# Zero points of the down projection as rows, and the order of words, group sums and tables around it

**Profile.** How to read it: one execution, slowest core, us unless ns; L and a number is a source line. 1 busy time by engine, 2 the same in 40 slices (tenths; PEclk the granted TensorE clock), 3 DMA queues, 4 the chain that set the end, 5 groups by cost and what they waited for, 6 DMA issues and landing times.

```text
span 52.7 us, 996 instructions; the slowest of 8 cores (51.6 to 52.7 us)
## 1 busy us (share of the span) xinstructions
PE 47.9 (91%) x242; PEld 29.7 (56%) x242; DVE 33.6 (64%) x74; ACT 22.6 (43%) x45; POOL 20.9 (40%) x51
## 2 busy tenths in 40 slices
PE   1999977999999999799999999999999999999900
PEld 1779966684564756134352446154258788888500
DVE  0005377899966999869899999999297580001230
ACT  0918965442634698373293448099230004002000
POOL 3797479900278945858000963008053000000000
PEclk9999999999999999999999999999999999999999
DMA  0399699899500000000000000000000000000023
GB/s 0 65 321 141 199 333 274 295 283 348 205 6 0 19 0 0 0 0 6 0 0 0 0 0 0 0 0 0 12 0 0 0 0 0 0 0 0 0 89 110
DMA packets 1589, 3.57 MB, mean 68 GB/s; under 512 B 176, under 2 KB 816, under 8 KB 1456
## 3 DMA queue, kind: packets, MB, share of 16 engines
q1 hardware_dynamic: 1440, 3.44, 23.4%
q10 hardware_dynamic: 144, 0.07, 0.5%
HBM read 3.25 MB, written 0.26 MB: 67 GB/s over the span
## 4 chain that ended last, share of the span: by engine, by line
PE 77%; DMA 9%; DVE 4%; issue 2%; SPq 2%; DVEq 1%
PE psum L711 38%; PE psum L732 18%; DMA table_words<-tables_in 9%; PE psum L681 4%; PE psum L726 2%; PE psum L697 2%; PE psum L777 2%; PE psum L670 2%; PE psum L677 2%; PE psum L793 2%; PE psum L719 1%; DVE hot_gu L380 1%; PE psum L845 1%; SPq L249 1%; PE psum L811 1%
## 5 line engine op out<-in xcount | busy, mean ns | idle before, releaser
L711 PE MATMUL psum<-w,x2T 128*128 128x512 f32 (+2 forms) x48 | 21.6, 567 | 0.0
L711 PEld LDWEIGHTS psum<-w,x2T 128*128 128x128 f32 x48 | 8.1, 189 | 7.0 <-issue 6.2
L414 DVE SCALAR_TENSOR_TENSOR w<-words,psum 128x512 f32<-128x512 uint8 (+1 forms) x19 | 10.9, 620 | 0.9 <-PE psum L681 0.7
L732 PE MATMUL psum<-w_down,hiddenT 128*128 128x266 f32 (+1 forms) x40 | 9.5, 386 | 0.0
L732 PEld LDWEIGHTS psum<-w_down,hiddenT 128*128 128x128 f32 x40 | 7.3, 190 | 1.8 <-issue 0.7
L422 DVE SCALAR_TENSOR_TENSOR w_down<-down_words,psum 128x512 f32<-128x512 uint8 (+1 forms) x9 | 5.7, 684 | 2.1 <-PE psum L677 2.0
L569 ACT ACTIVATE pool_scales<-psum 128x512 f32<-128x512 f32 (+1 forms) x7 | 4.1, 579 | 6.1 <-PE psum L681 4.9
L273 POOL TENSOR_TENSOR w<-pool_words,pool_scales 128x512 f32<-128x512 bf16 (+1 forms) x5 | 5.5, 1099 | 2.2 <-ACT pool_scales L569 1.8
L276 POOL TENSOR_TENSOR w_down<-pool_words,pool_scales 128x512 f32<-128x512 bf16 x2 | 2.3, 1169 | 5.5 <-ACT pool_scales L569 5.5
L358 DVE BATCH_NORM_STATS2 stats<-x 128x6 f32<-128x512 f32 x2 | 1.4, 688 | 4.6 <-DMA x<-x_in 4.6
L662 PE MATMUL psum<-const-bfloat16-1.0 128*128 128x256 bf16 x14 | 3.1, 418 | 1.1 <-PEq L101 1.1
(11 more groups left out here) (118 smaller groups left out, 67.0 us busy)
## 6 DMA issues: line engine op xcount, KB each, us to landing
words<-words_in SPq DMA_DIRECT2D x2, 512.0 KB, 6.1
down_words<-down_in SPq DMA_DIRECT2D x1, 1024.0 KB, 9.5
words<-words_in SPq DMA_DIRECT2D x1, 352.0 KB, 3.9
ctx<-ctx_in SPq DMA_DIRECT2D x1, 256.0 KB, 2.7
x<-x_in SPq DMA_DIRECT2D x1, 256.0 KB, 3.0
table_words<-tables_in SPq DMA_DIRECT2D x1, 130.5 KB, 4.7
zq<-zeros_in SPq DMA_DIRECT2D x1, 128.0 KB, 3.8
out<-y SPq DMA_DIRECT2D x1, 128.0 KB, 1.8
```

Source lines behind the costliest of these rows:

```text
L414: dve.scalar_tensor_tensor(out=w_gu[c][gu][:, t, 0:WIDTH[c]], in0=byte(words[c][:, gu, :], t), scalar=-CENTRE, in1=gather_bank(n)[:, 0:WID ...
L711: mm = pe.matmul(psum[:, acc_bank[c][gu], 0:width], x2T[:, t, :], w_gu[c][gu][:, t, 0:width], start=(t == 0), stop=(t == KT - 1), skip_gro ...
L732: return pe.matmul(down_ps[half][:, 0:width], hiddenT[:, i, :] if stationary is None else stationary, w_down[:, i, at:at + width], start=( ...
```

**Starting point.**

| what | value |
|---|---|
| time, median of 3 runs | 54.44 us (53.97 to 54.51) |
| profiled execution, its own time | 54.24 us |
| profiled execution, span of the slowest core | 52.7 us |
| spans of the 8 cores | 51.6 to 52.7 us |
| TensorE (PE) busy | 47.9 us (91%) |
| VectorE (DVE) busy | 33.6 us (64%) |
| ScalarE (ACT) busy | 22.6 us (43%) |
| GpSimd (POOL) busy | 20.9 us (40%) |
| chain that ended last | PE 77%, DMA 9%, DVE 4% |
| table_words transfer, issue to landing | 4.7 us |
| first words (352 KB), issue to landing | 3.9 us |

**Reference program.**

```python
x = x + tanh(g_xattn) * attention(ctx, ctx, layernorm(x))     # softmax over one axis, 128 x 128 scores
# GPTQ 4-bit weights, gate and up [512, 1376], down [1376, 512]:
#   W[k, n] = scales[g_idx[k], n] * (w4[k, n] - (z4[g_idx[k], n] + 1))
h = silu(layernorm(x) @ Wg) * (layernorm(x) @ Wu)
x = x + tanh(g_ffn) * (h @ Wd)
```

**Modification.** The words of the first chunk are issued in two transfers, once x is there, where they were issued in one, once ctx was there. The down zero points come as ten rows (scales, words, shifts) by a transfer of their own, and VectorE makes the table rows in place, late, where TensorE turned them and ScalarE copied them; the sign moves to the copy of the hidden sums. The group sums are copied and turned ahead of gather group two, and split ahead of the weights. The down table is turned with the down picks. The two zero parts of the last chunk are multiplied together, and the gate of that chunk is made later.

```diff
@@ sync
-            sp.wait_ge(ctx_loaded, 16)
-            sp.dma_start(words[0][:, :, :], words_in[0]).then_inc(words_loaded[0], 16)
+            sp.wait_ge(x_loaded, 16)
+            for gu in range(2):
+                sp.dma_start(words[0][:, gu, :], words_in[0][:, gu, :]).then_inc(first_words_loaded[gu], 16)
             sp.dma_start(zq[:, :, :], zeros_in).then_inc(zeros_loaded, 16)
...
             sp.dma_start(down_words[:, :, :], down_in).then_inc(down_loaded, 16)
+            sp.dma_start(zero_rows[SPARE:SPARE + GD, :, :], down_rows_in).then_inc(rows_loaded, 16)
@@ gpsimd
-            pool.memset(down_zeros_to_turn[:, :, :], 0.0).then_inc(turn_cleared, 1)
+            pool.wait_ge(turn_cleared, 2)
+            pool.memset(down_weight(2)[SPARE:P], 0.0).then_inc(rows_cleared, 1)
+            pool.wait_ge(rows_cleared, 1)
...
             form(0)
-            pool.wait_ge(turn_cleared, 3)
-            pool.tensor_copy(down_zeros_to_turn[:, :, SPARE:SPARE + GD], zero_parts[:, 0, GU_COLS:COLS].rearrange("p (b g) -> p b g", g=GD)).then_inc(down_zeros_placed, 1)
             form(1)
@@ vector
+            widen_sums()
             dve.wait_ge(valued, 1)
             dve.tensor_tensor(x2[:, :], x2_ps, x[:, :], ALU.add).then_inc(x2_made, 1)
-            widen_sums()
             unpack(words[1][:, 0, :], words_loaded[1])
             dve.wait_ge(x2_made, 1)
             bn_stats(1, x2[:, :])
             bn_aggr(1)
+            sum_split(0)
             weight(8)
-            sum_split(0)
+            sum_split(1)
             weight(9)
-            sum_split(1)
+            sum_split(2)
             weight(10)
-            sum_split(2)
...
-            gate(2)
             for n in (28, 29, 30):
                 weight(n)
+            gate(2)
             form_hidden(2)
             for n in (32, 33, 34):
                 weight(n)
+            dve.wait_ge(rows_loaded, 16)
+            dve.tensor_tensor(zero_rows[rows, 1, :], zero_rows[rows, 1, :], zero_rows[rows, 2, :], ALU.logical_shift_right).then_inc(row_step, 1)
+            dve.wait_ge(row_step, 1)
+            dve.tensor_scalar(zero_rows[rows, 1, :], zero_rows[rows, 1, :], table_words[rows, C_NIBBLE:C_NIBBLE + 1], None, ALU.bitwise_and).then_inc(row_step, 1)
+            dve.wait_ge(row_step, 2)
+            dve.wait_ge(rows_cleared, 1)
+            dve.scalar_tensor_tensor(out=down_weight(2)[rows], in0=split(zero_rows[rows, 1, :]), scalar=1.0 - CENTRE,
+                                     in1=split(zero_rows[rows, 0, :].bitcast(F32)), op0=ALU.add, op1=ALU.mult).then_inc(down_zeros_made, 1)
...
-            dve.tensor_copy(hidden[:, 2, SPARE:SPARE + GD], down_ps[0][:, HOT:SECOND]).then_inc(down_sums_copied, 1)
+            dve.tensor_scalar(hidden[:, 2, SPARE:SPARE + GD], down_ps[0][:, HOT:SECOND], -1.0, None, ALU.mult).then_inc(down_sums_copied, 1)
@@ scalar
             copy_two_tables(2, 1)
-            act.wait_ge(down_table_turned, 1)
-            act.activation(table[:, 6, :], table_ps[6], ACT.Copy).then_inc(down_table_copied, 1)
             copy_two_tables(4, 3)
...
             act.wait_ge(hot_down_turned, 1)
+            act.wait_ge(down_table_turned, 1)
             act.activation(pick_down[:, :, :], pick_down_ps.rearrange("p (c k) -> p c k", c=3), ACT.Copy).then_inc(pick_down_copied, 1)
-            act.wait_ge(down_zeros_turned, 1)
-            act.activation(down_weight(2)[SPARE:P], split(down_zeros_ps)[SPARE:P], ACT.Copy).then_inc(down_zeros_copied, 1)
+            act.activation(table[:, 6, :], table_ps[6], ACT.Copy).then_inc(down_table_copied, 1)
             centre_words(5)
             copy_scales(5)
-            gate_tanh(2)
             copy_hidden(1)
             centre_words(6)
             copy_scales(6)
+            gate_tanh(2)
             copy_hidden(2)
@@ tensor
-            pe.wait_ge(down_scales_placed, 3)
+            pe.wait_ge(sums_copied, 2)
             pe.wait_ge(table_copied, 4)
+            pe.transpose(turned_sums_ps, sums_wide[:, :, :, :, :].rearrange("p c m r g -> p (c m r g)"), ident[:, :]).then_inc(sums_turned, 1)
             pe.wait_ge(x2_made, 1)
-            turn_tables((6,))
             turn_tables((4, 5))
             gather_group(2)
             project(6)
-            pe.wait_ge(sums_copied, 2)
-            pe.wait_ge(down_table_copied, 1)
-            pe.transpose(turned_sums_ps, sums_wide[:, :, :, :, :].rearrange("p c m r g -> p (c m r g)"), ident[:, :]).then_inc(sums_turned, 1)
             project(7)
...
             mm.then_inc(hot_down_turned, 1)
-            pe.wait_ge(down_zeros_placed, 1)
-            pe.wait_ge(hiddenT_copied, 1)
-            for b in range(BLOCKS):
-                mm = pe.transpose(down_zeros_ps[:, b * P:(b + 1) * P], down_zeros_to_turn[:, b, :], ident[:, :])
-            mm.then_inc(down_zeros_turned, 1)
-
+            pe.wait_ge(down_scales_placed, 3)
+            turn_tables((6,))
             project(18)
             project(19)
             pe.wait_ge(pick_down_copied, 1)
             gather_group(6)
-            zeros_part(2, 0).then_inc(projected, 1)
-            pe.wait_ge(down_zeros_copied, 1)
+            pe.wait_ge(hiddenT_copied, 1)
             project(20)
             turn_hidden(1)
             project(21)
             project(22)
             gather_group(7)
-            zeros_part(2, 1)
+            for gu in range(2):
+                mm = zeros_part(2, gu)
+                if gu == 0:
+                    mm.then_inc(projected, 1)
             project(23).then_inc(projected, 1)
...
             wait_formed(GU_JOBS + 2)
+            pe.wait_ge(down_zeros_made, 1)
             pe.wait_ge(last_copied, 1)
```

More of the change, by code:

```diff
@@ L108, in build_program @@
     tables_in = dram("tables_in", [P, T_COLS], I32)
-    zeros_in = dram("zeros_in", [P, 2, COLS], I32)
+    zeros_in = dram("zeros_in", [P, 2, GU_COLS], I32)
+    down_rows_in = dram("down_rows_in", [GD, 3, D], I32)
     words_in = [dram(f"words{c}_in", [P, 2, WIDTH[c]], I32) for c in range(3)]
@@ L124, in build_program @@
         tables = table_words[:, :].bitcast(F32)
-        zq = sb("zq", [P, 2, COLS], I32)
+        zq = sb("zq", [P, 2, GU_COLS], I32)
         scales = tables[:, C_SCALES:C_SCALES + COLS]
@@ L128, in build_program @@
         scale_left = sb("scale_left", [P, COLS], F32)
-        z_words, z4 = sb("z_words", [P, COLS], I32), sb("z4", [P, COLS], I32)
-        z_float = sb("z_float", [P, COLS], F32)
-        zero_parts = sb("zero_parts", [P, PARTS, COLS], F32)
+        z_words, z4 = sb("z_words", [P, GU_COLS], I32), sb("z4", [P, GU_COLS], I32)
+        z_float = sb("z_float", [P, GU_COLS], F32)
+        zero_parts = sb("zero_parts", [P, PARTS, GU_COLS], F32)
         to_turn = sb("to_turn", [P, UNITS, GROUPS, ROWS], BF16)
         zeros_to_turn = sb("zeros_to_turn", [P, 2, BLOCKS, P], BF16)
-        down_zeros_to_turn = sb("down_zeros_to_turn", [P, BLOCKS, P], F32)
+        zero_rows = sb("zero_rows", [P, 3, D], I32)
         table = sb("table", [P, 7, D], BF16)
@@ L181, in build_program @@
         halves = [psum[:, bank].bitcast(BF16).rearrange("p (s n) -> p s n", s=2) for bank in range(6)]
-        table_ps = [halves[4][:, 0], halves[3][:, 0], halves[1][:, 0], halves[1][:, 1], halves[3][:, 0], halves[3][:, 1], halves[1][:, 0]]
+        table_ps = [halves[4][:, 0], halves[3][:, 0], halves[1][:, 0], halves[1][:, 1], halves[3][:, 0], halves[3][:, 1], halves[1][:, 1]]
         pick_gu_ps = halves[5][:, 0, 0:2 * P]
@@ L186, in build_program @@
         turned_sums_ps = psum[:, 1, HALF:HALF + P]
-        down_zeros_ps = psum[:, 0]
         turn_ps = [psum[:, 0], psum[:, 1], psum[:, 2]]
@@ L221, in build_program @@
             "first_table", "x_loaded", "ctx_loaded", "tables_loaded", "zeros_loaded", "down_loaded", "stored"))
-        words_loaded = [sem(f"words{c}_loaded") for c in range(3)]
+        first_words_loaded = [sem("gate_words_loaded"), sem("up_words_loaded")]
+        words_loaded = [None] + [sem(f"words{c}_loaded") for c in range(1, 3)]
         (ident_made, mean_diag_made, ident_d_made, ident_b_made, index_step, hot_made, hot_down_made, sum_hot_made, down_hot_made, half_pow_made) = (sem(n) for n in (
@@ L228, in build_program @@
              "down_scales_placed", "table_turned", "table_copied", "down_table_turned", "down_table_copied"))
-        (z_unpacked, zero_step, zeros_placed, zeros_turned, zeros_copied, down_zeros_placed, down_zeros_turned, down_zeros_copied) = (sem(n) for n in (
-            "z_unpacked", "zero_step", "zeros_placed", "zeros_turned", "zeros_copied", "down_zeros_placed", "down_zeros_turned", "down_zeros_copied"))
+        (z_unpacked, zero_step, zeros_placed, zeros_turned, zeros_copied, rows_loaded, rows_cleared, row_step, down_zeros_made) = (sem(n) for n in (
+            "z_unpacked", "zero_step", "zeros_placed", "zeros_turned", "zeros_copied", "rows_loaded", "rows_cleared", "row_step", "down_zeros_made"))
```

(23 more changed lines are left out.)

**Forecast.** TensorE's work and few stalls bound the kernel from 10.55 us almost to the end, the scale table's landing and VectorE's work before; 0.5 + 0.2 + 0.44 + 0.2 = 1.3 us off 54.44 gave 53.1 us, range 52.3 to 54.1.

**After the run.** The edit saved 1.5% of the run time.

The changed kernel takes 53.30 us (median of six runs, 53.15 to 53.84) where the kernel before took 54.13 us in the six runs beside it (the three of these that the prediction had gave 54.44). The ratio is 0.9846, with a 95% interval of 0.9809 to 0.9883: faster by 0.83 us, or 0.6 to 1.0 us.

A forecast was written before the change was run, and what follows sets the result against it.

The forecast's parts named there:

- the term of the start: Ahead of the probabilities: words issued after x leave the table less company, so it lands earlier; 0.5 us of at most 0.95 us.
- the term of the stall: Ahead of gather group three: early group sums let splits precede weights; 0.2 us of the 0.27 us stall goes.
- Float turns of the down zero points taken off TensorE: On TensorE: the four float turns of the down zero points leave, 0.44 us off.
- the row arithmetic is free: On VectorE before its long idle near the end: the row arithmetic replacing the turns should cost nothing.
- Two zero parts multiplied together: Last chunk on TensorE: a pair costs 0.21 us where one alone costs 0.22 us, so 0.2 us is saved.
- The late gate: Last chunk: the later gate has about two microseconds before its hidden tile is turned.
- Turns of the down table moved: On TensorE: four small turns, a third of 0.67 us, move later on the same engine; gain nothing.
- The way to no gain that the prediction feared: First words land over 1.3 us after VectorE wants them, moving the TensorE stretch back; about 54.5 us.

**Why the prediction was right in its range, and where a step of it missed.**

The prediction said 53.1 us from 54.44; the kernel took 53.30 us, and the kernel before 54.13 us in the runs beside it. Its sum of 1.3 us off stands against 0.83 us measured (0.6 to 1.0 us). The direction held and most of the terms did; the term of the start failed, and the term of the stall was too small.

**The main cause of the outcome.** TensorE is busy almost without a gap from the probabilities to the last product, and the change took work and one stall out of that stretch. From the end of the probabilities to the end of the last output sum it was 40.20 us before and is 39.28 us after, 0.92 us less on most cores and 0.89 us on the average one.

- *Float turns of the down zero points taken off TensorE, 0.44 us predicted:* held. The rows alone, put into the kernel before, shortened the stretch by 0.39 us; the other 0.05 us went to the projection behind the turns, which took 1.77 us in place of 1.72 us. That the row arithmetic is free held too: 1.86 us on VectorE, with 1.98 us of idle time left behind it.
- *Two zero parts multiplied together, 0.2 us predicted:* held. With these two products of the last chunk apart again, and its gate early again, the stretch grew by 0.21 us. The late gate cost nothing: the hidden tile was made at 40.17 us and turned at 42.03 us, near the two microseconds that were counted.
- *Splits of the group sums into their bf16 parts ahead of the weights, 0.2 us predicted of a stall of 0.27 us ahead of the third gather of scales:* the order did what was forecast, but the size was too small and its working did not hold. The stall cost 0.34 us in the kernel before, its gap of 0.27 us and 0.07 us by which the gather behind it was slower (0.40 us, and 0.33 us without the gap). With the sums handled as before the stretch grew by 0.40 us, and with only the splits put back behind the weights by 0.47 us. The prediction had the last weight end near where the last split had ended, which by itself would leave the stall. The last weight ends 0.8 us sooner than that, 10.32 us behind TensorE's first product with the probabilities (core 7 after) where the last split had ended 11.14 us behind it (core 0 before). One reason is that the last split was slow only where it stood: behind the last weight it began during GpSimd's product and took 0.69 us in the kernel before (0.89 us with the splits alone put back), and ahead of that product it takes 0.35 us. The Trainium skill, page "SBUF — State Buffer", section "Who interferes with whom", says that a VectorE instruction with two inputs in SBUF and a GpSimd instruction that reads SBUF exclude each other, the later one waiting for the whole of the earlier. The traces agree that the later one waits: the split, 0.34 us long alone, ends 0.14 to 0.16 us behind GpSimd's product on every core where it starts during it, and a weight tile with one input in PSUM keeps its 0.68 us.
- *Turns of the down table moved, nothing predicted:* held by the rows of the chain; not run by itself. From TensorE's first product with the probabilities to the third gather it is 11.72 us before and 11.24 us after (cores 1 and 5), less by the 0.27 us of the stall and the 0.22 us of the turns, which come back later as 0.22 us. The three parts tested by themselves give 0.39 + 0.21 + 0.40 = 1.00 us, 0.08 us more than all together. The kernel with the sums handled as before shows where that lies: there the time to the third gather is 11.58 us, only 0.14 us less for the 0.22 us of turns gone, with a longer gap (0.32 us for 0.27 us) and a longer projection (0.64 us for 0.59 us).
- *Words issued later, so that the table lands earlier, 0.5 us predicted:* failed; it gave nothing that can be measured. The table's transfer took 3.6 us on the average core before and after, so it landed no sooner. The end of the probabilities was at 9.76 us on the average core before and at 9.80 us after, and with the words issued as before, all else as changed, the kernel took 0.9852 of the time before where the whole change took 0.9846; a gain of up to some 0.35 us would be hidden by the noise of that comparison, 0.5 us would not. The failing step was to take the chain of the slowest core for that of all. There the table held VectorE up for 0.75 us; on the seven others the first use of the table came 1.36 us after x landed, behind VectorE's work on x. And with the words held back until the table had landed, two cores of eight still waited 0.5 to 0.7 us for it, so the words of the same core are not what makes it late; what does stays open. The way to no gain that the prediction feared, first words that land too late, did not come: VectorE waited for them on none of the eight cores.

That 53.1 us came so close is in part luck. The two errors pull in opposite ways (0.5 us too much at the start, 0.14 us too little at the stall), and the sum was taken off 54.44 us, where the kernel before takes 54.13 us in six runs: off that it gives 52.8 us. The stretch fell by 0.92 us and the time by 0.83 us; the storing of the output at the end took 0.14 us longer in the profiled execution, for a reason that stays open.

**What to carry to other kernels.**

Before a wait on the chain of the slowest core is priced, look whether the other cores have it: what one core shows once can be an accident of its transfers, while a stretch that agrees on six or more of the eight to 0.03 us can be taken apart term by term. Where one engine is full, price its removed instructions by their rows in the chain, and they come out (0.39 for 0.44, 0.21 for 0.2). A stall's row is less sure: its gap differed with the order of the work ahead of it (0.27, 0.32 and 0.40 us in three kernels), and the gather behind it took 0.07 us more each time. When two orders of the same operations are compared, look at what runs on GpSimd beside each of them, for an operation's duration can depend on it.

**What the runs showed of the hardware that was not expected.**

- A VectorE split of 128x128 with both inputs in SBUF took 0.34 to 0.35 us alone and 0.65 to 0.89 us when it began during a GpSimd product that reads SBUF. After the change the next unpacking of words runs beside that product, on core 7 in 0.88 us in place of 0.53 us, off the chain of waits.
- When TensorE's instructions had been stopped by the last split, the weight load of the gather came about 0.5 to 0.6 us behind the end of that split (21.69 to 22.22 us in the kernel before, 21.28 to 21.91 us with the splits put back). In the changed kernel the last split ends at 19.93 us, and the gather follows the projection without a gap.
- VectorE operations on 10 partitions of 512 elements took 0.69, 0.48 and 0.69 us, about as long as such operations on 128 partitions (0.69 us for a sum, 0.53 us for an unpacking, 0.68 us for a weight tile).
